# A decoder layer on one core: the attention phase written out tile by tile, with expert 0, the up-weight jobs and the choice of experts placed anew

**Profiler page.** One profiled execution on the slowest core, in us unless ns is written; L12 is line 12 of the kernel. 1 busy time (PEld: TensorE's weight loads), 2 busy tenths in 40 slices (PEclk: granted clock), 3 DMA queues, 4 the chain that ended last, 5 costly groups with the idle time before them and its releaser, 6 DMA issues.

```text
span 1148.7 us, 14072 instructions
## 1 busy us (share of the span) xinstructions
PE 1042.4 (91%) x4920; PEld 820.0 (71%) x4920; DVE 708.4 (62%) x1150; ACT 403.9 (35%) x623; POOL 288.5 (25%) x239
## 2 busy tenths in 40 slices
PE   4899999999589635899999999999999999999997
PEld 3677777777477523777777777877777777878885
DVE  6544745746686744766764976773985864555542
ACT  4232423423134321453424253533343434322221
POOL 3245455554342110200142110131120132100021
PEclk9899999999899666899999999999999999999999
DMA  7013342532410016052446144337133417044421
GB/s 266 26 60 120 132 158 88 192 135 88 166 28 1 29 40 258 1 206 101 164 165 221 39 156 148 114 137 284 55 137 120 160 69 279 28 165 151 164 69 56
DMA packets 47852, 142.88 MB, mean 124 GB/s; under 512 B 3496, under 2 KB 14632, under 8 KB 42160
## 3 DMA queue, kind: packets, MB, share of 16 engines
q1 hardware_dynamic: 28720, 118.71, 28.2%
q10 hardware_dynamic: 19072, 23.35, 6.3%
HBM read 114.66 MB, written 27.39 MB: 124 GB/s over the span
## 4 chain that ended last, share of the span: by engine, by line
PE 41%; DVE 12%; DMA 3%; issue 3%; ACT 2%; POOL 1%; DVEq 0%; ACTq 0%
PE f_h L116 7%; PE f_h L118 7%; PE f_h L117 7%; PE f_h L2170 3%; PE f_y L116 3%; PE f_y L118 3%; PE f_y L117 3%; DMA f_down_raw<-in_down_stream 2%; DMA weights<-in_w 2%; DVE f_work L1911 2%; DVE f_work L1903 2%; PE f_y L2360 1%; DVE f_row_max L1981 1%; DVE f_q_mem L1931 1%; PE f_z_sum L116 1%
## 5 line engine op out<-in xcount | busy, mean ns | idle before, releaser
L116 PE MATMUL f_h<-f_xT_hi,f_up 128*128 128x512 f32 x352 | 139.8, 397 | 1.8 <-issue 1.1
L117 PE MATMUL f_h<-f_xT_hi,f_up 128*128 128x512 f32 x352 | 137.9, 392 | 0.0
L118 PE MATMUL f_h<-f_xT_lo,f_up 128*128 128x512 f32 x352 | 137.2, 390 | 0.0
L116 PE MATMUL ring<-w_hi,xT_hi 128*128 128x512 f32 x256 | 111.2, 434 | 15.1 <-DVE w_lo L754 15.1
L1503 POOL TENSOR_TENSOR f_down_lo<-f_down_raw,f_down_hi 128x512 fp32r<-128x512 f32 x44 | 61.0, 1389 | 229.6 <-ACT f_down_hi L1553 229.6
L1708 ACT ACTIVATE f_work<-f_h 128x512 f32<-128x512 f32 x88 | 52.4, 595 | 169.8 <-PE f_h L2170 114.5
L1903 DVE TENSOR_TENSOR f_work<-f_work,f_weightT 128x512 f32<-128x512 f32 x88 | 65.4, 743 | 70.0 <-ACT f_work L1708 69.0
L1514 POOL TENSOR_TENSOR weights<-weights,f_rows 128x512 f32<-128x512 f32 (+1 forms) x24 | 33.3, 1418 | 292.1 <-ACT f_rows L1635 182.5
L1911 DVE TENSOR_TENSOR f_work<-f_h,f_work 128x512 f32<-128x512 f32 x88 | 60.9, 692 | 70.1 <-PE f_h L118 64.8
L118 PE MATMUL ring<-w_lo,xT_hi 128*128 128x512 f32 x256 | 104.0, 406 | 0.0
L117 PE MATMUL ring<-w_hi,xT_lo 128*128 128x512 f32 x256 | 103.9, 406 | 0.0
(11 more groups left out here) (305 smaller groups left out, 2276.5 us busy)
## 6 DMA issues: line engine op xcount, KB each, us to landing
f_up<-up_scratch SPq DMA_DIRECT2D x44, 1408.0 KB, 6.1
f_down_raw<-in_down_stream ACTq DMA_DIRECT2D x44, 256.0 KB, 3.5
weights<-in_up_stream SPq DMA_DIRECT2D x11, 704.0 KB, 5.1
up_scratch<-tokens SPq DMA_DIRECT2D x11, 704.0 KB, 3.1
up_scratch<-scaled_w SPq DMA_DIRECT2D x11, 704.0 KB, 3.5
f_x<-x_scratch SPq DMA_DIRECT2D x7, 1024.0 KB, 8.6
x_tok<-in_x SPq DMA_DIRECT2D x4, 1024.0 KB, 5.5
out<-f_x SPq DMA_DIRECT2D x8, 512.0 KB, 3.0
```

The costliest lines, as they stand in the source:

```text
L116: pe.matmul(out, lhs_hi, rhs_hi, start=start, stop=False)
L117: pe.matmul(out, lhs_lo, rhs_hi, start=False, stop=False)
L118: return pe.matmul(out, lhs_hi, rhs_lo, start=False, stop=stop)
```

**Old kernel.**

| | us |
|---|---|
| median of 3 runs | 1150.32 (1149.33 to 1150.97) |
| the profiled execution | 1150.53 |
| its span, first to last instruction | 1148.7 |
| TensorE busy | 1042.4 (91%) |
| VectorE busy | 708.4 (62%) |
| ScalarE busy | 403.9 (35%) |
| GpSimd busy | 288.5 (25%) |

**Reference program.**

```python
x = layernorm(x + attn(x, Wq, bq, Wk, bk, Wv, bv, Wg, bg, Wo, bo))
x = layernorm(x + xattn(x, fside, ctx))
x = layernorm(x + ffn(x, gate_w, w1, w3, w2, a1, b1, a3, b3, a2, b2))
```

**Patch.** The first phase is written out as 16 tiles on each engine, with no loop. Expert 0 is spread over tiles 5 to 15: channel maxima in 5 and 6, scales in 7, quantising in 8 to 10, the first linear layer in 10 and 11, the second's maxima in 11, its quantising in 12 to 14, its product in 14 and 15. The bank order follows a table. Up jobs go two to a tile in tiles 1 to 5 and one in tile 6, in two sets of buffers (the low part is written over the raw weights; the second set lies in `scaled_w` and the quantised buffers). The weights are scaled in four pieces instead of one, the clamp is a step of its own, and `linear_out` takes tiles singly or in pairs. ScalarE makes the high part of the first x tile after the first two attention weights instead of ahead of them. In the mixture, VectorE chooses and weighs before the channel maxima of the weights, and SyncE loads up slot 0, waits for expert 1's weights, and then loads slots 1 and 2.

```diff
+EXPERT_BESIDE = {
+    (6, 5): [(0, MX), (0, MW)], (7, 2): [(0, RS), (0, SS)], (9, 3): [(0, XT0), (0, XT1)],
+    (10, 2): [(0, SW), (0, WT0), (0, WT1)],
+    (10, 3): [(0, OX[0])], (10, 4): [(0, OX[1])], (10, 5): [(0, OX[2])], (11, 0): [(0, OX[3])],
+    (11, 5): [(1, MX), (1, MW)], (12, 2): [(1, RS), (1, SS)], (13, 4): [(1, XT0)],
+    (14, 2): [(1, SW), (1, WT0)],
+    (14, 3): [(1, OX[0])], (14, 4): [(1, OX[1])], (14, 5): [(1, OX[2])], (15, 0): [(1, OX[3])],
+}
...
+JOBS = {g: [(2 * g - 2, 0), (2 * g - 1, 1)] for g in range(1, 6)}
+JOBS[6] = [(10, 1)]
...
+            for j, where in JOBS[1]:
+                load_up(j, where)
+            for g in range(TILES):
+                coming = JOBS.get(g + 1, [])
+                if g == 6:
                     load_w(0)
+                for j, where in JOBS.get(g, []):
+                    store_up(j, where)
+                    if where == 1 and ends_batch(g):
+                        load_x(batch_of(g) + 1)
+                    for other in coming:
+                        if other[1] == where:
+                            load_up(*other)
+                if g == 8:
                     load_w(1)
...
+            for g in range(TILES):
+                jobs = {where: j for j, where in JOBS.get(g, [])}
+                if g == 8:
+                    scale_weights(0, (0, 1))
+                if g == 13:
+                    scale_weights(1, (0, 1))
+                if has_next(g):
+                    rotate(g + 1, 0)
+                    rotate(g + 1, 1)
+                if 0 in jobs:
+                    split_up(jobs[0], 0)
+                if g == 8:
+                    scale_weights(0, (2, 3))
...
+                residual(g)
+                if has_next(g, 2):
+                    split(g + 2)
+                if 1 in jobs:
+                    split_up(jobs[1], 1)
+                if g == 14:
+                    expert_residual((0, 1))
+            expert_residual((2, 3))
...
-            x_hi(0, 0)
...
             weight_hi(0)
             weight_hi(1)
-            x_hi(0, 1)
-            qk_out(0, 0, PQ)
+            x_hi(0)
+            x_hi(1)
+            qk_out(0, PQ)
             weight_hi(2)
...
+            for g in range(TILES):
+                more = has_next(g)
+                jobs = {where: j for j, where in JOBS.get(g, [])}
+                if 0 in jobs:
+                    round_up(jobs[0], 0)
+                if g == 9:
+                    quantised(0, 0)
...
+                if more:
+                    qk_out(g + 1, PK)
...
+                if more:
+                    v_out(g + 1)
+                if g == 7:
+                    channel_rows(0)
+                if g == 9:
+                    transposed_out(0, 0)
+                if g == 12:
+                    channel_rows(1)
+                attT_hi(g)
+                if more:
+                    exponential(g + 1)
+                if g == 13:
+                    quantised(1, 0)
+                if more:
+                    gate_out(g + 1)
...
+                if 1 in jobs:
+                    round_up(jobs[1], 1)
+                if g == TILES - 1:
+                    expert_deviation()
+                    expert_normalise()
+                if ends_batch(g):
+                    deviation(batch_of(g))
...
+            for g in range(TILES):
+                if g == 5:
+                    channel_top(0, 0)
+                if g == 7:
+                    channel_ratio(0)
+                if g == 8:
+                    row_scale(0, 0)
+                if g == 9:
+                    row_scale(0, 1)
+                if g == 11:
+                    linear_out(0, (2, 3))
...
+                mask_state(g, 1)
+                if g == 7:
+                    channel_scale(0)
+                if g == 8:
+                    round_rows(0, 0)
+                if g == 9:
+                    round_rows(0, 1)
+                if g == 11:
+                    channel_top(1, 1)
...
+                attend(g)
+                if has_next(g):
+                    rotated_sum(g + 1, 0)
+                if g == 10:
+                    linear_out(0, (0,))
+                if g == 14:
+                    linear_out(1, (0,))
+                attT_lo(g)
+                if g == 6:
+                    channel_top(0, 1)
+                if g == 8:
+                    clamp(0, 0)
+                if g == 9:
+                    clamp(0, 1)
+                if g == 11:
+                    activated()
+                    channel_top(1, 0)
+                if has_next(g):
+                    rotated_sum(g + 1, 1)
+                    features(g + 1, 0)
+                    features(g + 1, 1)
+                if g == 7:
+                    scale_tokens(0)
...
+                if g == 15:
+                    expert_variance()
+                add_residual(g)
+                if g == 15:
+                    expert_shift()
+                if ends_batch(g):
+                    variance(batch_of(g))
+                if has_next(g):
+                    mask_state(g + 1, 0)
+                if ends_batch(g):
+                    normalise(batch_of(g))
...
+                if g == 13:
+                    transposed(1, 0)
...
                 load_expert_tokens(0)
-                for f in range(SLOTS):
+                load_up(0)
+                sp.wait_ge(we_loaded, PRIMED + 16)
+                for f in range(1, SLOTS):
                     load_up(f)
...
-                for i in range(2):
-                    channel_top(b, 0, i)
+                channel_top(b, 0, 0)
                 dve.wait_ge(consts_loaded, PRIMED + 16)
                 choose(b)
                 weigh(b)
+                channel_top(b, 0, 1)
                 mask_adapters(b)
```

More of the change, by code:

```diff
@@ L50 @@
 OX = tuple(f"out{t}" for t in range(TT))
[L53 to L63, removed]
@@ L67 @@
[L67 to L101, removed]
@@ L106, with bank_of, own, experts @@
+PLACES = {key: n for n, key in enumerate(ring_order())}
+def bank_of(kind, a, item):
+    n = PLACES[kind, a, item]
+    return n % RING, n // RING, n // RING + 1
+def own(g, item):
+    return bank_of("tile", g, item)
+def experts(which, item):
+    return bank_of("expert", which, item)
+JOBS = {g: [(2 * g - 2, 0), (2 * g - 1, 1)] for g in range(1, 6)}
+JOBS[6] = [(10, 1)]
 F = 1408
@@ L607, in attT_hi @@
-            def attT_hi(b, t):
-                k, _, done, _ = slot(b, t, AT)
+                    .then_inc(drained[k], 1)
+            def attT_hi(g):
+                k, _, done = own(g, AT)
                 act.wait_ge(filled[k], PRIMED + done)
-                if not (isinstance(b, int) and tile_no(b, t) == 1):
-                    before = ahead(b, t, -1)
-                    k_out, _, done, _ = slot(*before, OUT)
+                if g:
+                    k_out, _, done = own(g - 1, OUT)
@@ L819, in attend @@
                                   DEN_EPS, 2.0, ALU.add, ALU.mult).then_inc(den_ready, 1)
-                k, _, done, _ = slot(b, t, PG)
+                k, _, done = own(g, PG)
                 dve.wait_ge(drained[k], PRIMED + done)
-                if not (isinstance(b, int) and tile_no(b, t) == 1):
-                    before = ahead(b, t, -1)
-                    k, _, done, _ = slot(*before, AT)
+                if g:
+                    k, _, done = own(g - 1, AT)
                     dve.wait_ge(filled[k], PRIMED + done)
@@ L871, in normalise @@
                 dve.wait_ge(rstd_ready, PRIMED + b + 1)
-                kept = x1 if isinstance(b, int) and b == 0 else x_tok
+                kept = x_tok if b else x1
                 for t in range(TT):
@@ L1110, in output @@
-            def output(b, t):
-                k, free, _, step = slot(b, t, OUT)
-                k_at, _, done, _ = slot(b, t, AT)
+                for i in range(NG):
+                    last = pe.transpose(ring[k][:, bass.ts(i, P)], att[:, bass.ts(i, P)], ident[:, :])
+                last.then_inc(filled[k], 1)
+            def output(g):
+                k, free, _ = own(g, OUT)
+                k_at, _, done = own(g, AT)
                 pe.wait_ge(drained[k_at], PRIMED + done)
-                if isinstance(b, int) and tile_no(b, t) == 1:
+                if g == 0:
```

873 lines of the change are left out of this document (395 added, 478 removed).

**Predicted.** Plain tiles were taken as bound by TensorE, batch 3 by expert 0's VectorE work and a load, the mixture's start by a load. 5.4 + 10.5 + 11.9 - 39.7 - 9.5 = -21.4, giving 1129.1 us, range 1114 to 1143.

**Effect.** New time over old: 0.9833, so faster.

The changed kernel takes 1131.07 us (median of 4 runs, 1128.95 to 1133.21), the kernel before 1150.53 in the same comparison: a ratio of 0.9833 with an interval of 0.9811 to 0.9854. The prediction was 1129.1, range 1114 to 1143. The profiled execution of the change is its fastest, 1128.95; its span is 1127.1 against 1148.7, so the traces differ by 21.6 us, the medians by 19.5. Where the time went is read from the traces, and sums to the 21.6.

What follows compares the result with a forecast made beforehand.

Steps and rivals of the forecast that it cites:

- Start: Kernel start: TensorE's first matmul at 19.3 instead of 13.9, the whole delay going through the chain, +5.4 us.
- Tiles 1 to 5: First phase: a second up job per tile makes GpSimd slow VectorE, 0.5 us a tile, 2.5 in all.
- a sign of being wrong: First phase: the prediction is wrong if tiles 1 to 5 take over 22 us.
- Tile 6 to 11: First phase: waits of 3.2, 0.9, 2.0, 1.2, 0.3 and 1.8 us, beside expert 0's matmuls, +10.5 over tiles 5 to 11.
- Tile 8: First phase: batch 1's normalise, row maximum and rounding in a row, beside GpSimd scaling weights, 2.0 us of waits.
- the second rival: GpSimd blocks VectorE: tiles 1 to 5 lose +7.0, tiles 8 to 14 another +7.0; 1143.1 us, chance 0.20.
- Tile 12 to the mixture: Tile 12's q transpose to the mixture's first matmul: 101.9 us instead of 141.6, so -39.7.
- Start of the mixture: Mixture's first transposes to first hidden tile: choosing ahead and earlier weights, 29.4 us instead of 38.9, so -9.5.
- everything hides: Tiles 1 to 14: all 15.2 us of waits are absorbed by slack; 1113.9 us, chance 0.17.
- the choice brings nothing: Mixture start: the first hidden tile waits for something else, such as the up slot; 1138.6 us, chance 0.04.
- the slower case: First phase: expert 0's VectorE work, 47.3 us, comes out as TensorE's waits; 1161.2 us, chance 0.04.
- the gap that the prediction named: Plain tiles: VectorE's 4.7 us of idle time ahead of the second state mask, taken to hide maxima and row maxima.

Runs made afterwards that it cites:

- five small moves: First x expansion ahead again, GpSimd's split between the rotations, and tile 8 roundings/clamps, ScalarE's expert work and channel maxima moved, against the changed kernel: 1111.81 us.

**Why the prediction was right.**

The sum met the trace to 0.2 us (-21.4 against -21.6), and that is in part luck. Each large term came out near its size, but the table's lines miss by -1.0, -0.4, +2.2, -2.6, -1.2 and +2.8, which cancel.

**The bound.** Expert 0 was moved from a stage in which TensorE waited into one in which it was the bound. The price of that is its matmuls, and the gain is batch 3's idle time; both came out as read from rows: the tile with the most expert work, tile 10, took 25.95 with 25.33 us of matmuls in it.

**Start.** TensorE's first wait ended at 18.54 instead of the 19.3 forecast. GpSimd's split of the first x tile took 1.26 us instead of the 1.84 of the earlier trace rows: VectorE's low parts ran beside its first 0.6 us there and end 0.1 us after its start here. That nearly the whole delay goes through was right (4.6 at the first matmul, 4.4 at the first q transpose), and undoing it gave the 4.4 back.

**Tiles 1 to 5.** The 2.5 us forecast were 3.6 in tiles 2 to 5, near the value taken between 0 and 1.9 a tile. Tile 4 took 22.43, over the 22 that the prediction set as a sign of being wrong. The way was another one: not the features came late for the q transpose, but ScalarE's second exponential behind the slowed sums, behind that the gate and the high part of x in ScalarE's line, so GpSimd's low part, for which TensorE then waited 0.44 us ahead of a projection.

**Tile 6 to 11.** The working gave 3.2 for tile 6's wait; it was 1.5 for the gate and 0.5 for GpSimd's low part, and the rest matmuls. The waits for the features that it expected ahead of tiles 7, 9 and 12 came as waits for the gate's eviction, 1.5 and 1.4, ahead of 7 and 12, and not at all ahead of 9. Tiles 6 and 7 came out in size (3.3 and 2.95 us over a plain tile, against 4.2 and 2.95 with their matmuls). **Tile 8** is the term of these that was mis-sized: 2.0 forecast, 5.9 measured, of which 1.5 is a lower clock that six of nine executions do not have. The sentence "the four roundings took 1.67 alone and 4.40 beside GpSimd, and GpSimd scales weights here: 2.0" took both ends and chose low. Here the second rival was right: the roundings took their slow form, 4.95. The clock that can fall behind the 2.1 us wait is a price that it did not have. Moving the roundings gave 2.4 back beside that. Tile 9 had the opposite miss: 1.2 forecast beside its matmuls' 1.06, 1.15 in all (1.8 where tile 8 kept its clock). Tiles 10 and 11 took 5.3 and 2.8 over a plain tile, against 5.1 and 3.2.

**Tile 12 to the mixture.** 22.52, 23.18, 23.42 and 30.17 us against 22.7, 23.2, 24.1 and 31.9. The wait of 1.82 for the quantised x stood where it was expected.

**Start of the mixture.** 28.15 against 29.4, with 1.4 for the masks instead of 12.7. The experiments bear out each half of this edit, and that it is worth 9.5 at the first hidden matmul.

**The rest of the mixture** was costed at nothing, and that step was wrong: it gave back 2.8. The stretch was taken as unchanged because its work is. But VectorE's loop lies at another place among its instructions, and the jump back took 3.69 us instead of 0.56, which made the second batch 3.3 longer. Nothing in the trace of before bounds that term; its neighbour was there, as waits of 0.6 at the same place. And the new wait for the adapters left TensorE at the lower clock for 2.7 us, which had cost 1.4 by the second hidden tile.

Of the rivals, "everything hides" needs an order that the change does not have, "the choice brings nothing" fell with the first hidden matmul, and the slower case was nowhere near: the long maxima at the head of tiles lay in the gap that the prediction named.

**What to carry to other kernels.**

When work is spread into tiles that one engine bounds, cost its own matmuls there first, and then look at each moved instruction for the two things that decide its wait: whether it stands ahead of something the bounding engine will soon need (here within the 1.6 us that the prediction took as cover), and what GpSimd does at that moment. Order inside an engine's line was worth as much here as the whole change (19 us of five small moves against 19.5). A rewrite that changes only the number of instructions ahead of a loop can change the loop.

**What the runs showed of the hardware.**

*Sharing with GpSimd.* A 128x512 sum of two SBUF operands took VectorE 1.35 to 1.78 us beside GpSimd and 0.69 without it; a minimum with a constant 1.40 and 0.43; four roundings 4.95 beside it almost throughout, 2.69 beside it in part, and 1.67 alone.

*The loop's jump.* Counted in the program that each engine gets, VectorE's loop begins behind 596 instructions in the kernel before, behind 682 in the change, 782 with 100 memsets, and 852 with 170. The wait at the jump was 0.56, 3.69, 3.56 and 0.58 us: 596 and 852 lie 256 apart. The Trainium skill, "Runtime: NRT & Kernel Launch", section "Instruction fetch mechanics", says that instructions are fetched in blocks of 256, two of which are held, and that a jump out of these waits for a fetch; the equal waits at a distance of 256 agree with the blocks. That the jump waits at both 682 and 782 and not at 596 does not follow from two held blocks alone. Worked out from that page's figure, a loop of 315 instructions would reach into a third block from 58 neighbouring places of the 256 at which it can begin in a block, and 682 and 782 lie 100 apart. What else decides it was not tried.

*The clock behind a wait.* A wait of TensorE can cost more than its length: behind 3.65 us idle the clock was 0.50 for 4 us (2.0 us lost), behind 3.63 us in the change 0.50 for 2.7 us (1.4 lost), and in tile 8 of the change the window with a wait of 2.14 us had 0.94 in the mean. It is not the same in all executions: the same tile 8 with a wait of 2.12 us ran at 1.00 and took 1.5 us less, and tile 13, with a wait of 1.8 us in each, ran at 1.00 in the change and at 0.93, 1.55 us longer, in the versions with 100 memsets, with the loop written out and with the split between the rotations.
